# ScalarE copies the turned maximum between the copies of a projection piece, and the next group's products with themselves move to slots 9 and 11 of a transport stage

## The chip, the cores and the metric

One NeuronCore of one Trainium2 chip runs the whole program. The metric is the device time of one execution in microseconds (us), median of several runs. The engines are TensorE (PE in the rows; its weight loads are PEld), VectorE (DVE), ScalarE (ACT), GpSimd (POOL) and the DMA queues behind SyncE (SP). SBUF is the on-chip memory, PSUM the accumulators that TensorE writes.

## What is computed

The reference sends x (16 x 512 x 192) through five blocks, each added to the running rows `h`. The two that matter here are the self-attentions with 12 heads and 16 columns per head (`_L0_attn_ref` and the attention inside `_L0_ffn_ref`), and the transport attention `_L1_attn_ref`:

```python
# attention, for each of 16 batches of (pooled) 128 rows
q, k, v = split(x @ qkv_w.T + qkv_b)
attn = softmax(einsum('bhnd,bhmd->bhnm', q, k) * scale)
out = einsum('bhnm,bhmd->bhnd', attn, v)
...
# transport: a kernel of the products of normalised rows with themselves
qn = q / (norm(q) + 1e-08)
C = where(eye, 1000.0, 1.0 - einsum('bhnd,bhmd->bhnm', qn, qn))
log_K = -C / 0.1
for _ in range(10):
    log_u = log_marg - logsumexp(log_K + log_v[..., None, :], axis=-1)
    log_v = log_marg - logsumexp(log_K + log_u[..., :, None], axis=-2)
z = exp(log_u[..., :, None] + log_K + log_v[..., None, :])
z = where(eye, 1.0, z / max(z))
attn = softmax(z * scale); out = attn @ v
```

Ahead of these stand a windowed attention, behind them a mixture of experts and a quantised feed-forward block; the change does not touch them.

## The kernel before, in words

The program is written by hand, engine by engine: each engine has one function with its instructions in order, and semaphores (`wait_ge`, `then_inc`) tie them together. Nothing reorders them, so an instruction that waits holds up all that stand behind it on its engine.

**Attention (names with f_).** The two attentions are 32 units of 128 rows (`u`), four to a block. The loop over `u` has the same shape on each engine; in one turn it finishes unit `u` and starts unit `u + 1`. On TensorE (lines 1005 to 1024) a turn is: scores of `u + 1` (`f_scores`, L948); one of the next block's projection pieces or a value product (`f_qk_piece`, L919; `f_v_product`, L933); the output projection of `u - 1` (`f_project`, L992); the turn of the row maxima of `u + 1` (`f_turn_max`, L953); the turn of input rows (`f_turn_x`, L905); probabilities times values of `u` (`f_pv`, L982); then the turned scores of `u + 1` (`f_turned_scores`, L966 and L970), which start from the copied maximum and so wait for ScalarE. Where the turn had a piece, a value product follows.

A block of queries and keys takes three pieces, which go with the first three units of the block before (`f_piece_of`): the first piece has query columns, the second key columns, the third the rest of both. ScalarE brings a piece from PSUM to SBUF in `f_qk_out` (L1438 to L1450): four masked copies for the first piece (L1446), two copies for the second (L1443), two masked copies and one copy for the third (L1446, L1449). In its turn ScalarE has, in this order: the piece's copies or a value copy (`f_take_v`, L1454), the turned maximum (`f_max_out`, L1459), the input rows (`f_x_out`, L1431 or L1434), the exponentials (`f_exp`, L1465), and, with a piece, the value copy. VectorE takes the row maxima (L1783), normalises (L1645 to L1649) and adds residuals (L1796). Pieces, value products and their copies share one PSUM bank.

**Transport (names with t_).** Eight groups of two batches each make 20 half steps: 48 small products on TensorE (`t_half_step`, L1211), then a rescale on VectorE (`rescale`, L2018 to L2030) on which the group's next half step waits. A stage has 20 slots `p`; in stage `s` group `s` does its first ten half steps in every second slot and group `s - 1` its last ten in the others, the new group first in even stages and second in odd ones (`l1_slot`). Between the half steps each engine has work of other groups at fixed slots: TensorE spreads and applies the scales of group `s - 2` (slots 1, 2, 5, 12, 14: L1221, L1232, L1239, L1244) and turns and projects the output of group `s - 3` (slots 3, 4, 9, 11: L1259, L1268, L1276); VectorE multiplies the kernels (slots 3, 4, 6, 7, L2035), takes row maxima (slots 8 to 11, L2042, then L2046), the head maximum (slot 13, L2050 to L2052) and writes the output rows (slot 13, L2077 to L2083).

The kernel of the next group, `s + 1`, is made in the same stage. TensorE multiplies the rows with themselves, one batch at a time (`t_gram`, L1196); ScalarE takes the exponential twice, rounded and in full (`kernel_exp`, L1570); POOL clears the diagonals and subtracts to get the low part (`kernel_lo`, L726 and L730). The second product waits for the exponentials of the first, since both use the same four banks, and the first half step of the next stage waits for both low parts. `t_gram` also waits until VectorE's multiplications of slots 3 to 7 have read those banks.

Of the kernel before, what the change touches and what calls it, by code (L numbers as in the profile page):

```python
# [8 lines left out]
ACT = mybir.ActivationFunctionType  # L9
# [104 lines left out]
def build(nc, x, packed, w1, w2, out):  # L114
    with ExitStack() as ctx:
# [93 lines left out]
        f_q = [[f_take(2 * TB).rearrange("p (c n) -> p c n", c=2) for _ in range(2)] for _ in range(2)]  # L209
        f_k = [f_take(2 * TB).rearrange("p (c n) -> p c n", c=2) for _ in range(2)]  # L210
# [78 lines left out]
        def f_qk_bank(g):  # L289
            return ps[0][:, (3, 0, 1)[g] if g < 3 else 3, :]  # L290
# [481 lines left out]
        def _(pe):  # L772
# [411 lines left out]
            def t_gram(i):  # L1184
                pe.wait_ge(*after("a_qT", i + 1))
                if i == 0:
                    pe.wait_ge(*after("a_qT", B))
                    pe.wait_ge(*after("a_v", B // 2))
                else:
                    pe.wait_ge(*after("t_exp", i))  # L1190
                if i >= 6:
                    pe.wait_ge(*after("t_ku", 4 * (i // 2 - 2)))
                for g in range(GROUPS):
                    for j in range(4):
                        q = qT_all[32 * j:32 * j + HD, g, i * P:(i + 1) * P]
                        last = nc.tensor.matmul(ps[0][:, j, g * P:(g + 1) * P], q, q, start=True, stop=True)  # L1196
                last.then_inc(sem("t_gram"), 1)
# [82 lines left out]
            for stage in range(-1, L1_GROUPS + 3):  # L1280
                pre, post, done = group(stage + 1), group(stage - 2), group(stage - 3)
                for p in range(L1_STEPS):
                    if l1_slot(stage, p) in step_no:
                        t_half_step(*l1_slot(stage, p))
                    if post is not None:
                        if p == 1:
                            t_turn_u(post)
                        if p == 2:
                            t_u_rows(2 * post)
                        if p == 5:  # L1290
                            t_u_rows(2 * post + 1)
                        if p == 12:
                            t_turn_max(post)
                        if p == 14:
                            t_spread_max(post)
                    if done is not None:
                        if p == 3:
                            t_pv(2 * done)
                        if p == 4:
                            t_pv(2 * done + 1)  # L1300
                        if p == 9:
                            t_turn_o(done)
                        if p == 11:
                            t_project(done)
                    if pre is not None:
                        if p == 11:
                            t_gram(2 * pre)
                        if p == 13:
                            t_gram(2 * pre + 1)
            pe_turn_all(pe, "q")  # L1310

# [71 lines left out]
        def _(act):  # L1383
# [51 lines left out]
                                                bias=const("ln1_b")[:, c:c + 1], scale=const("ln1_g")[:, c:c + 1])  # L1435
                last.then_inc(sem("f_xT"), 1)

            def f_qk_out(g):  # L1438
                block, j = g // 3, g % 3
                act.wait_ge(sem("f_qk"), g + 1)  # L1440
                for rows, to, c in ((MAIN, MAIN, 0), (SIDE, SIDE_TO, 1)) if j < 2 else ((LAST, LAST, 1),):
                    if j == 1:
                        last = nc.scalar.activation(f_k[block % 2][to, c, :], f_qk_bank(g)[rows], ACT.Copy)  # L1443
                        continue
                    for par, mask in enumerate((f_even, f_odd)):
                        last = nc.scalar.activation(f_q[block % 2][par][to, c, :], f_qk_bank(g)[rows], ACT.Identity,  # L1446
                                                    bias=f_zero[rows], scale=mask[rows])
                if j == 2:
                    last = nc.scalar.activation(f_k[block % 2][LAST, 1, :], f_qk_bank(g)[64:P], ACT.Copy)  # L1449
                last.then_inc(sem("f_qkT"), 1)  # L1450
# [6 lines left out]
            def f_max_out(u):  # L1457
                act.wait_ge(sem("f_mturned"), u + 1)
                nc.scalar.activation(f_mT[u % 2], ps[0][0:HC, 0, 0:P // 2].bitcast(BF16),  # L1459
                                     ACT.Copy).then_inc(sem("f_mT"), 1)  # L1460
# [11 lines left out]
            for w in range(4):  # L1472
                f_take_v(w)
            for g in range(3):
                f_qk_out(g)
            for u in range(-1, U + 1):
                piece, ahead = f_piece_of(u), 0 <= u and u + V_AHEAD < U
                if piece is not None:
                    f_qk_out(piece)
                elif ahead:  # L1480
                    f_take_v(u + V_AHEAD)
                if u + 1 < U:
                    f_max_out(u + 1)
                if u + 9 < U:
                    f_x_out(u + 9)
                if u + 1 < U:
                    f_exp(u + 1)
                if piece is not None and ahead:
                    f_take_v(u + V_AHEAD)
# [805 lines left out]
```

## Time and profile before

| | |
|---|---|
| median of 3 runs | 1428.75 us (1426.06 to 1431.24) |
| profiled execution | 1426.64 us, its span 1424.8 us |
| PE busy | 1084.4 us (76%) |
| PEld busy | 855.1 us (60%) |
| DVE busy | 816.6 us (57%) |
| ACT busy | 498.2 us (35%) |
| POOL busy | 239.3 us (17%) |
| mean granted clock of TensorE | 0.83 of full speed |

The profile is that of one execution; its times start at the start of the span. An engine's busy share is a mean over stages with different limits, so the stretches around the change are read by themselves: attention lies between about 318 and 565 us, the transport stages between about 904 and 1300 us. In a row of the timeline the first number is the start and the second the time taken; `x3` counts merged instructions; the brackets at the end give the engine's idle time before and who ended it. The modelled ends of matmuls overlap the next start by some tenths.

### The profile page before, as it was taken

The page shows a single profiled execution, that of the slowest core. Times are in us where ns is not written, and L with a number is a line of the kernel's source. Part 1 is how long each engine was busy: PE and PEld are TensorE (multiplying, and loading weights), DVE is VectorE, ACT ScalarE, POOL GpSimd, SP SyncE. Part 2 cuts the span into 40 slices and gives each one's busy share as a digit, 9 for nine tenths or more (in the row PEclk, how much of TensorE's full clock was granted, in tenths as well). Part 3 has the DMA queues.
Part 4 walks back from the last instruction along what each step waited for, and adds up shares of the span by engine and source line. Part 5 has one row for each costly group of instructions (what it writes and reads, how often), then busy time and mean ns, then how long its engine had stood idle before and what let it go on. Part 6 is the DMA issues. An engine that isn't in the chain of part 4 may idle for free.

```text
span 1424.8 us, 41383 instructions
## 1 busy us (share of the span) xinstructions
PE 1084.4 (76%) x18016; PEld 855.1 (60%) x18016; DVE 816.6 (57%) x2088; ACT 498.2 (35%) x1062; POOL 239.3 (17%) x249
## 2 busy tenths in 40 slices
PE   5999999968999997636999706468988988853351
PEld 2666666645777776634777506367888888753130
DVE  3555555543676666442444337245777777646686
ACT  1444444434555552422444303311333232232130
POOL 3300000345000000071000071333333122000000
PEclk9999999987999998557999958659789798655565
DMA  7400000413000000131111120000000000000001
GB/s 240 124 24 24 24 24 24 113 51 99 4 2 2 2 1 2 50 120 51 51 52 54 41 80 4 1 3 4 4 4 4 4 4 4 3 1 1 0 0 44
DMA packets 33351, 47.83 MB, mean 34 GB/s; under 512 B 5187, under 2 KB 26134, under 8 KB 33046
## 3 DMA queue, kind: packets, MB, share of 16 engines
q1 hardware_dynamic: 30102, 38.89, 9.3%
q0 software_dynamic: 3072, 6.30, 1.5%
q8 instruction: 146, 2.39, 0.7%
q14 instruction: 31, 0.25, 0.1%
HBM read 32.76 MB, written 12.41 MB: 32 GB/s over the span
## 4 chain that ended last, share of the span: by engine, by line
PE 57%; DVE 17%; POOL 12%; ACT 9%; issue 3%; DMA 1%; POOLq 0%; ACTq 0%; DVEq 0%
PE ps L795 7%; PE ps L1211 7%; PE ps L1088 5%; PE ps L1113 4%; POOL big L726 3%; PE ps L800 3%; POOL big L730 3%; PE ps L919 3%; PE ps L970 3%; PE ps L816 2%; ACT big L1446 2%; PE ps L948 2%; POOL rows_dram L705 2%; PE ps L1259 2%; POOL big L713 2%
## 5 line engine op out<-in xcount | busy, mean ns | idle before, releaser
L1211 PE MATMUL ps<-big 128*128 128x32 bf16 x7680 | 218.1, 181 | 51.9 <-DVE big L2030 25.5
L1211 PEld LDWEIGHTS ps<-big 128*128 128x128 bf16 x7680 | 207.6, 99 | 63.6 <-DVE big L2030 29.6
L795 PE MATMUL ps<-big,consts 128*128 128x512 f32 x192 | 98.5, 639 | 14.0 <-DVE consts L1630 14.0
L1670 DVE TENSOR_REDUCE big<-ps 128x6 bf16<-128x1536 f32 x32 | 56.2, 1757 | 82.7 <-PE ps L816 82.7
L2018 DVE TENSOR_REDUCE big<-ps 128x24 f32<-128x48 f32 x160 | 32.8, 205 | 116.4 <-PE ps L1211 115.7
L726 POOL TENSOR_SCALAR_AFFINE_SELECT big<-big 128x1536 f32<-128x1536 f32 (+1 forms) x32 | 48.8, 1547 | 222.2 <-ACT big L1570 222.2
L1783 DVE TENSOR_REDUCE big<-ps 128x12 bf16<-128x1536 f32 x32 | 56.2, 1756 | 50.0 <-PE ps L948 50.0
L1570 ACT ACTIVATE big<-ps,neg_reg 128x1536 bf16<-128x1536 f32 (+1 forms) x32 | 47.5, 1536 | 96.2 <-PE ps L1196 96.2
L1088 PE MATMUL ps<-big 128*128 x390 | 71.3, 331 | 0.5 <-DVE big L1947 0.5
L1521 ACT ACTIVATE big<-ps 128x512 f32<-128x512 f32 x78 | 34.2, 488 | 106.0 <-PE ps L1088 106.0
L1584 ACT ACTIVATE big<-big 128x128 f32<-128x128 f32 x192 | 57.0, 388 | 38.7 <-DVE big L2059 38.7
L1961 DVE TENSOR_REDUCE big<-ps 128x192 f32<-128x384 f32 x39 | 21.7, 557 | 80.3 <-PE ps L1113 80.3
L1465 ACT ACTIVATE big<-ps 128x512 f32<-128x512 f32 x96 | 50.4, 598 | 46.6 <-PE ps L970 46.6
L795 PEld LDWEIGHTS ps<-big,consts 128*128 128x128 f32 x192 | 34.1, 197 | 53.1 <-issue 51.8
L1408 ACT ACTIVATE big<-ps 128x512 f32<-128x512 f32 x96 | 50.4, 598 | 44.3 <-PE ps L844 43.5
L1113 PE MATMUL ps<-big 128*128 x468 | 63.7, 286 | 1.4 <-DVE big L1954 1.4
L713 POOL DMA_INDIRECT big<-results_dram,consts x32 | 30.3, 947 | 175.6 <-DMA results_dram<-big 166.1
L1391 ACT ACTIVATE big<-big,f_sel 96x128 f32<-96x128 f32 (+2 forms) x96 | 41.8, 482 | 35.1 <-DVE big L1657 34.9
L800 PE MATMUL ps<-consts,big 128*128 128x192 f32 x256 | 49.4, 336 | 5.1 <-DVE big L1661 5.1
L1088 PEld LDWEIGHTS ps<-big 128*128 128x128 bf16 x390 | 37.2, 99 | 25.9 <-issue 2.1
L1113 PEld LDWEIGHTS ps<-big 128*128 128x128 bf16 x468 | 42.7, 98 | 14.7 <-issue 1.7
L674 POOL MEMSET big<- 128x768 bf16 x5 | 3.7, 737 | 279.0 <-DMA big<-w_dram 249.5
(363 smaller groups left out, 2312.2 us busy)
## 6 DMA issues: line engine op xcount, KB each, us to landing
big<-x_dram SPq DMA_DIRECT2D x16, 384.0 KB, 3.3
rows_dram<-big SPq DMA_DIRECT2D x1, 3744.0 KB, 13.4
big<-rows_dram SPq DMA_DIRECT2D x39, 96.0 KB, 2.0
results_dram<-big SPq DMA_DIRECT2D x39, 96.0 KB, 1.6
big<-w_dram SPq DMA_DIRECT2D x12, 288.0 KB, 3.6
big<-w_dram SPq DMA_DIRECT2D x16, 192.0 KB, 3.8
consts<-packed_dram SPq DMA_DIRECT2D x1, 2443.0 KB, 11.5
big<-w_dram SPq DMA_DIRECT2D x4, 576.0 KB, 7.0
```

The costliest lines, as they stand in the source:

```text
L713: nc.gpsimd.indirect_dma_start(out=taken[j], out_offset=None, in_=ys, in_offset=bass.IndirectOffsetOnAxis(ap=place_i[:, j % 2, j // 2:j // ...
L726: nc.gpsimd.affine_select(out=blocks, in_=blocks, compare_op=ALU.not_equal, fill=0.0, base=0, pattern=[[0, HEADS], [-1, P]], channel_multi ...
L795: last = nc.tensor.matmul(o, qk_weights(w, c, j), xT[:, c, :], start=(c == 0), stop=(c == 1))
L800: last = nc.tensor.matmul(o[:, t * C:(t + 1) * C], xT[:, c, at:at + P], w[:, c, 2 * C:3 * C], start=(c == 0), stop=(c == 1))
L1088: last = nc.tensor.matmul(m_hidden(half), side, e_at(expert, k * HIDDEN + cols.start, cols.stop - cols.start), start=(k == 0), stop=(k == ...
L1113: last = nc.tensor.matmul(o[:, 0:n], part[i % 2][:, cols], e_at(expert, at, n), start=(m == 0 and part is e_hi), stop=(m == HT - 1), skip_ ...
L1211: last = nc.tensor.matmul(sums_wide(g, k), kernel_part(i, part)[:, at:at + P], x, start=(part == 0), stop=(part == 1), skip_group_check=True)
L1408: nc.scalar.activation(f_pT[u % 2][:, r * TB:(r + 1) * TB], ps[1][:, r, :], ACT.Exp, scale=SCALE).then_inc(sem("tk_p"), 1)
L1465: nc.scalar.activation(f_pT[u % 2][:, r * TB:(r + 1) * TB], ps[1][:, r, :], ACT.Exp, scale=SCALE).then_inc(sem("f_p"), 1)
L1584: last = nc.scalar.activation(block, block, ACT.Exp, scale=l1_sv[:, at:at + 1])
L1670: nc.vector.tensor_reduce(f_mx[u % 2].rearrange("p (r n) -> p r n", r=GROUPS)[:, :, 0:2], ps[0][:, 0:3, :].rearrange("p r (a k) -> p r a k ...
L1783: nc.vector.tensor_reduce(f_mx[u % 2].rearrange("p (r n) -> p r n", r=GROUPS)[:, :, 0:4], ps[0][:, 0:3, :].rearrange("p b n -> p (b n)").r ...
```

## The change

On ScalarE `f_qk_out` is cut in two. `f_qk_begin` waits for the piece and makes its first copy, `f_qk_end` makes the others and signals that the piece is out. In a turn of the loop the copy of the turned maximum now stands between the two. On TensorE the two products of the next group move from slots 11 and 13 to slots 9 and 11 of a stage. The line numbers behind the edits move by up to 15.

```diff
                     if pre is not None:
+                        if p == 9:
+                            t_gram(2 * pre)
                         if p == 11:
-                            t_gram(2 * pre)
-                        if p == 13:
                             t_gram(2 * pre + 1)
...
-            def f_qk_out(g):
+            def f_qk_begin(g):
                 block, j = g // 3, g % 3
                 act.wait_ge(sem("f_qk"), g + 1)
-                for rows, to, c in ((MAIN, MAIN, 0), (SIDE, SIDE_TO, 1)) if j < 2 else ((LAST, LAST, 1),):
-                    if j == 1:
-                        last = nc.scalar.activation(f_k[block % 2][to, c, :], f_qk_bank(g)[rows], ACT.Copy)
-                        continue
+                if j == 1:
+                    nc.scalar.activation(f_k[block % 2][MAIN, 0, :], f_qk_bank(g)[MAIN], ACT.Copy)
+                    return
+                rows = MAIN if j == 0 else LAST
+                nc.scalar.activation(f_q[block % 2][0][rows, j // 2, :], f_qk_bank(g)[rows], ACT.Identity,
+                                     bias=f_zero[rows], scale=f_even[rows])
+
+            def f_qk_end(g):
+                block, j = g // 3, g % 3
+                if j == 1:
+                    last = nc.scalar.activation(f_k[block % 2][SIDE_TO, 1, :], f_qk_bank(g)[SIDE], ACT.Copy)
+                else:
+                    rows = MAIN if j == 0 else LAST
+                    last = nc.scalar.activation(f_q[block % 2][1][rows, j // 2, :], f_qk_bank(g)[rows], ACT.Identity,
+                                                bias=f_zero[rows], scale=f_odd[rows])
+                if j == 0:
                     for par, mask in enumerate((f_even, f_odd)):
-                        last = nc.scalar.activation(f_q[block % 2][par][to, c, :], f_qk_bank(g)[rows], ACT.Identity,
-                                                    bias=f_zero[rows], scale=mask[rows])
+                        last = nc.scalar.activation(f_q[block % 2][par][SIDE_TO, 1, :], f_qk_bank(g)[SIDE], ACT.Identity,
+                                                    bias=f_zero[SIDE], scale=mask[SIDE])
                 if j == 2:
                     last = nc.scalar.activation(f_k[block % 2][LAST, 1, :], f_qk_bank(g)[64:P], ACT.Copy)
                 last.then_inc(sem("f_qkT"), 1)
...
                 if piece is not None:
-                    f_qk_out(piece)
+                    f_qk_begin(piece)
                 elif ahead:
                     f_take_v(u + V_AHEAD)
                 if u + 1 < U:
                     f_max_out(u + 1)
+                if piece is not None:
+                    f_qk_end(piece)
```

ScalarE in attention, from the exponentials of one unit to the value copy of the next, a unit with a first piece in the second of the two attentions. Before (L1446 copies of the piece, L1459 the maximum, L1434 the input rows, L1465 exponentials, L1454 values):

```order
L1465 ACTIVATE big<-ps 128x512 x3
L1446 ACTIVATE big<-ps,f_sel 96x512 x2
L1446 ACTIVATE big<-ps,f_sel 32x512 x2
L1459 ACTIVATE big<-ps 96x128
L1434 ACTIVATE big<-ps,consts 96x128 x2
L1465 ACTIVATE big<-ps 128x512 x3
L1454 ACTIVATE big<-ps 128x12x16
```

And now (L1445, L1454 and L1458 copies of the piece, L1471 the maximum, L1477 exponentials, L1466 values):

```order
L1477 ACTIVATE big<-ps 128x512 x3
L1445 ACTIVATE big<-ps,f_sel 96x512
L1471 ACTIVATE big<-ps 96x128
L1454 ACTIVATE big<-ps,f_sel 96x512
L1458 ACTIVATE big<-ps,f_sel 32x512 x2
L1434 ACTIVATE big<-ps,consts 96x128 x2
L1477 ACTIVATE big<-ps 128x512 x3
L1466 ACTIVATE big<-ps 128x12x16
```

The copy of the maximum has moved ahead of three of the four copies; all else keeps its place.

TensorE in a transport stage with output work (stages 3 to 6), from slot 8 to slot 15; a half step is 48 records of L1211, L1196 is one product, L1268 the turn and L1276 the projection of the output, L1239 and L1244 the turn and the spread of maxima:

```order
 L1211 MATMUL ps<-big 128x32 x192
 L1268 MATMUL ps<-ident,big 96x128 x4
+L1196 MATMUL ps<-big 128x128 x12
 L1211 MATMUL ps<-big 128x32 x96
 L1276 MATMUL ps<-consts,big 128x192 x4
```

```order
 L1211 MATMUL ps<-big 128x32 x48
 L1239 MATMUL ps<-ident,big 24x128
-L1211 MATMUL ps<-big 128x32 x48
-L1196 MATMUL ps<-big 128x128 x12
-L1211 MATMUL ps<-big 128x32 x48
+L1211 MATMUL ps<-big 128x32 x96
 L1244 MATMUL ps<-big,ones 128x24
```

The product behind slot 9's turn is new, the one behind slot 13 is gone; the one behind the projection of slot 11 stays in its place, but is now the second batch's and no longer the first's.

## Rows read from the trace of the kernel before

**Rows 1.** Timeline of one unit with a first piece: TensorE, ScalarE, VectorE's row maxima.
```profile
397.45 2.89 ACT L1446 ACTIVATE big<-ps,f_sel 96x512 f32<-96x512 f32 x4 [1.21 <-PE ps L919]
398.23 0.22 PE L953 MATMUL ps<-identb,big 128*96 128x128 bf16 x1
...
400.37 0.27 ACT L1459 ACTIVATE big<-ps 96x128 bf16<-96x128 bf16 x1
400.66 0.80 ACT L1434 ACTIVATE big<-ps,consts 96x128 f32<-96x128 f32 x2
...
400.69 0.23 PE L966 MATMUL ps<-big,f_sel 32*128 32x128 bf16 x3 [1.24 <-ACT big L1459]
...
402.13 0.92 PE L933 MATMUL ps<-consts,big 128*128 128x192 f32 x4
402.26 1.57 ACT L1465 ACTIVATE big<-ps 128x512 f32<-128x512 f32 x3 [0.80 <-PE ps L970]
402.98 1.17 PE L948 MATMUL ps<-big 32*128 32x128 f32 x24
403.71 0.35 ACT L1454 ACTIVATE big<-ps 128x192 f32<-128x192 f32 x1
404.21 1.96 PE L919 MATMUL ps<-big,consts 128*128 128x512 f32 x4
404.27 1.76 DVE L1783 TENSOR_REDUCE big<-ps 128x12 bf16<-128x1536 f32 x1 [1.25 <-PE ps L948]
```

**Rows 2.** Waits in attention, 318 to 560 us: total us, times, longest us.
```profile
PE ps L966 <- ACT big L1459: 12.5, 14, 1.8
```

**Rows 3.** Timeline of TensorE: turned scores of the first, a third-piece and the last first-piece unit.
```profile
338.69 0.23 PE L966 MATMUL ps<-big,f_sel 32*128 32x128 bf16 x3 [1.84 <-ACT big L1459]
...
416.04 0.23 PE L966 MATMUL ps<-big,f_sel 32*128 32x128 bf16 x3 [0.39 <-ACT big L1459]
...
519.75 0.23 PE L966 MATMUL ps<-big,f_sel 32*128 32x128 bf16 x3 [1.46 <-ACT big L1459]
```

**Rows 4.** Waits in the transport stages, 900 to 1300 us: total us, times, longest.
```profile
PE ps L1211 <- POOL big L730: 21.8, 8, 10.9
```

**Rows 5.** Timeline of TensorE: a step of stage 0, starts of stages 2, 4, 5.
```profile
950.36 1.47 PE L1211 MATMUL ps<-big 128*128 128x32 bf16 x48 [1.14 <-DVE big L2030]
...
984.55 2.73 PE L1211 MATMUL ps<-big 128*128 128x32 bf16 x96 [3.19 <-POOL big L730]
...
1062.06 2.67 PE L1211 MATMUL ps<-big 128*128 128x32 bf16 x96 [1.98 <-POOL big L730]
...
1102.82 1.37 PE L1211 MATMUL ps<-big 128*128 128x32 bf16 x48 [0.82 <-POOL big L730]
```

**Rows 6.** Timeline of stage 4: slots 10 and 11, both products, exponentials, POOL, slot 16.
```profile
1081.91 2.71 PE L1211 MATMUL ps<-big 128*128 128x32 bf16 x96
...
1085.95 0.95 PE L1196 MATMUL ps<-big 16*128 16x128 f32 x24
...
1086.97 2.97 ACT L1570 ACTIVATE big<-ps,neg_reg 128x1536 bf16<-128x1536 f32 x2 [4.22 <-PE ps L1196]
...
1090.01 3.05 POOL L726 TENSOR_SCALAR_AFFINE_SELECT big<-big 128x1536 f32<-128x1536 f32 x2 [28.01 <-ACT big L1570]
1090.04 0.95 PE L1196 MATMUL ps<-big 16*128 16x128 f32 x24 [0.48 <-issue]
...
1095.12 3.98 PE L1211 MATMUL ps<-big 128*128 128x32 bf16 x144 [1.21 <-DVE big L2030]
```

**Rows 7.** Two lines of VectorE: xcount, duration ns min/median/max, first and last start us.
```profile
L2081 DVE TENSOR_TENSOR hs<-hs,big x8: 557/974/1392, 1051.3 to 1293.9; 128x384 f32<-128x384 f32 x8
...
L2083 DVE BATCH_NORM_STATS2 allstats<-hs x16: 341/352/362, 1052.8 to 1294.8; 128x6 f32<-128x192 f32 x16
```

**Rows 8.** Stretches of attention: us, busy (x) of PE, PEld, DVE, ACT, POOL, granted clock, DMA share, GB/s.
```profile
340.00:370.00 30.00, 29.48 (x376) 21.90 (x370) 15.98 (x27) 14.28 (x30) 7.93 (x12) 0.89 0.20 61
...
430.00:460.00 30.00, 29.16 (x400) 22.23 (x400) 20.33 (x51) 16.52 (x37) 0.00 (x0) 0.94 0.01 2
```

More of the change, by code:

```diff
@@ L1474, in _ @@
             for g in range(3):
-                f_qk_out(g)
+                f_qk_begin(g)
+                f_qk_end(g)
             for u in range(-1, U + 1):
```

## The prediction

> **What bounds the kernel now.** The core runs a chain of stages, and the two that the change touches lie one behind the other: the second and third attention (about 318 to 565 us) and the transport stages (904 to 1300 us). I read first the waits of each stretch, then the timeline of one unit or stage, and ask who is late and what the others do meanwhile.
>
> In attention TensorE is the busy engine. All it ever waits for ScalarE's copy of the turned maximum is 12.5 us, in 14 places [rows 2]. They are of two kinds: the seven units with a first piece (query, four copies of 0.72 us) wait between 1.24 and 1.84, the seven with a third piece (three copies) about 0.4 [rows 3]; the seven second pieces (two copies) cost nothing. In the timeline of a first-piece unit [rows 1] one sees why: the maximum is turned at 398.45 (398.23 + 0.22), but ScalarE is inside the four copies from 397.45 to 400.34, copies the maximum from 400.37, and the turned scores start at 400.69, 1.24 after TensorE was free (399.45).
>
> In the transport stages TensorE waits for POOL's low part of the next group's kernel at the start of each stage, 21.8 us in eight places [rows 4]; 10.9 of it is the very first, which no slot can move since both products stand ahead of all steps there. The other seven make 10.9 together. They are uneven [rows 5]: 3.19 into stage 2, 1.98 into stage 4 and as much into 6, where the new group steps first, 0.82 into 5 and about as much into 7, where it steps second. The chain behind such a wait [rows 6]: first product at 1085.95, exponentials from 1086.97, POOL from 1090.01 without a gap to 1102.76, TensorE at 1102.82 [rows 5]. POOL runs without a gap, so only the first of the two products sets when it ends.
>
> **Part one, ScalarE's order.** No instruction is added; the copy of the maximum (0.27) moves ahead of three, one or two copies of the piece. Third piece: the maximum's copy then ends before TensorE is free, and what is put behind it (two copies of at most 0.72, then the input copies) ends before the scores that the exponentials need. The whole wait goes: 7 x 0.4, 2.9 of the 12.5 us.
>
> First piece, worked through with the durations of [rows 1]: first copy to 398.17, maximum 398.48 to 398.75, scores from 399.45 (1.24 earlier) to 400.89 (their length is 402.13 - 400.69 = 1.44). ScalarE's other three copies end at 400.92, so the value product, which writes the bank they read, starts at 400.97; 0.85 later the next scores, which with 1.23 end at 403.05. But ScalarE now has three copies and two input copies (0.80) between the maximum and the exponentials: these start at 401.74 instead of 402.26, end after 1.45 at 403.19, and the value copy behind them at 403.54. The next key product, at 404.21 before, waits for that copy (same bank) and starts at 403.59. So of 1.24 only 0.6 comes back: ScalarE is late next. This holds for the four units with two input copies: 2.4. One unit has an input copy of 0.37 instead (the same sum gives 1.05), one has none and a wait of 1.46 [rows 3] (1.15), and in the one with 1.84 TensorE is at half clock, so that ScalarE keeps up (1.8). First pieces: 6.4; part one: 9.3 us.
>
> VectorE bears it: it idled 1.25 before the maxima that follow.
>
> **Part two, slots 9 and 11 for 11 and 13.** The same matmuls, in other places. In stage 4 the first product goes to 1081.91, behind slot 9's turn, 4.0 earlier [rows 6], so POOL would end at 1098.7 instead of 1102.8: no boundary of this kind waits for it any more. What it costs: before, one product (0.9) stood ahead of slot 12 and one between 13 and 14, with 0.48 of waiting for the exponentials. Now both stand ahead of slot 12, so slots 12 and 13 start 0.9 later. The second product's 0.9 + 0.48 between 13 and 14 go, but they bought nothing: at slot 16 TensorE waits 1.21 for VectorE [rows 6], which after slot 13's rescale does the head maximum and the output rows without a pause. That row of work starts 0.9 later and slot 16 with it. So stages 3 to 6, which have output work, gain their wait less 0.9: 1.1, -0.1, 1.1, -0.1, together 2.0.
>
> Stage 1 has no such work. The product moves by two half steps (2.6 [rows 6], the row of 96), POOL ends 2.6 earlier, and of 3.19 there remain 0.6: 2.6 gained. The two boundaries left (into stages 1 and 3) have 2.2 of the 10.9; into stage 1 one group is alone and TensorE idles 1.14 ahead of every step anyway [rows 5], so I take 1.0 for both. Part two: 5.6 us. Its bounds: nothing, if VectorE's lateness eats each wait (and below that, by the rival on VectorE), and 10.9 if it costs nothing. The wait on the transports that the products carry is met: slot 9's half step needs VectorE's slot 7, and the last transport (0.7) follows at once.
>
> **Sum.** 9.3 + 5.6 = 15 us. The profiled execution took 1426.64 (span 1424.8), which makes 1411.6; it is 2.1 under the median of the runs shown (1428.75), so the forecast is 1413.7.
>
> **The rivals.**
> *ScalarE sets the pace in first-piece units.* If the exponentials and the value copy end no earlier than before, these units give nothing and only third pieces (2.9) and part two count: 8.5, 1420.2. For it: the forecast already leaves 0.6 of 1.24. Against: the four copies' order does not change their sum, and the 0.8 of idle time that ScalarE had before the exponentials [rows 1] is now used.
>
> *VectorE waits for POOL.* A product of two SBUF inputs on VectorE (L2081) takes 0.56 with POOL idle and 1.39 with POOL's selects running [rows 7]. POOL's work now starts around slot 11, and one such product (row maxima times v, slot 11, L2046) falls beside it; the turn of the maxima and slot 13 follow it. Held to the end of a select (1.5, half of the two in [rows 6]) in five stages it costs 7.5, part two becomes -2, and the time 1421.4. I expect some 0.2 of it a stage, since slot 12's rescale is late anyway.
>
> *More than the waits.* The granted clock was 0.89 over 340 to 370 and 0.94 over 430 to 460 [rows 8]; between its two levels, 1.2 and 2.4 GHz, that is 6.6 and 3.6 us at the lower one, each behind a first-piece wait, and work done at twice the speed would take half of it: up to 5 us. If these stretches go, or part two's 0.9 is hidden (4 x 0.9), the gain is 19 to 24: 1405 to 1410. Against: five like waits of 1.24 left the clock at its higher level.
>
> *Slower.* The row maxima of slots 8 to 11 (four a stage, read from SBUF) now partly run beside POOL. If reductions were held as the product of two inputs is, up to three operations a stage would wait, each for a select of 1.5: 4.6 in five stages, 23 us, against 15: 1437. It decides from 3 us a stage. Statistics from SBUF, an operation of one input, take 0.34 to 0.36 in all stages [rows 7], beside POOL or not, which speaks against it; no row shows a reduction from SBUF beside POOL. The Trainium skill, page "SBUF — State Buffer", section "Who interferes with whom", says that on trn2 a tensor_reduce never contends with GpSimd; by that the 23 us fall away and the sum stays, without it they remain possible. No run here shows it yet.
>
> *The change does nothing*: the maximum is not ready earlier, or the products wait for their own semaphores. The rows show the maximum turned 1.9 before its copy, so I give it little: 1428.75.
>
> **How the numbers follow.** Forecast 0.60 (its own range 1409 to 1418); ScalarE 0.14; more 0.13; VectorE 0.08; slower 0.03; nothing 0.02. About 0.3% (4.3 us) is what a measurement of this kernel tells from no change. Faster: the first three and three quarters of the VectorE case, whose worst end stays within 4.3 us: 0.93, taken as 0.91 for what I have not seen; within: 0.06; slower: 0.03. The range runs from the rival with more (1404.5) to the ScalarE and VectorE cases (1421.5).
>
> **What would show it.** In attention: the waits for the maximum's copy gone in all 14 units; in first-piece units a new wait of some 0.5 us of the next key product, released by the value copy, and the exponentials about 0.5 earlier against the unit's start. In transport: the waits for POOL reduced to about 0.6 into stage 2 besides the first 10.9; slots 12 and 13 some 0.9 later within stages 3 to 6, slot 16's wait for VectorE longer. Wrong if part one brings under 5 or over 13 us, if row maxima take over 1 us, or if the time of stages 3 to 6 grows.

## The result, and the profile after

The changed kernel took 1404.65 us (median of 4 runs, 1404.28 to 1405.69), the kernel before 1428.85 beside it (4 runs, 1426.06 to 1431.24). The ratio of the two is 0.983, 95% interval 0.981 to 0.985. The gain is 24.2 us where 15 was forecast. The time lies at the very end of the range (1404.5), in the rival "more than the waits". The profiled execution took 1405.69 with a span of 1403.9; against the span before (1424.8) that is 20.9 us: 14.6 in attention, 5.8 in transport, 0.5 elsewhere. The medians add 3.3, since the execution profiled before lay 2.2 under its median and this one lies 1.0 above.

The page's shares and chain of the changed kernel:

```profile
PE 1077.7 (77%) x17997; PEld 852.0 (61%) x18016; DVE 822.9 (59%) x2088; ACT 498.9 (36%) x1062; POOL 239.8 (17%) x249
...
PE 61%; DVE 20%; ACT 8%; POOL 7%; issue 4%; DMA 1%; ACTq 0%; POOLq 0%; DVEq 0%
```

ACT and POOL are as busy as before. PE is busy 6.7 us less with the same instructions, which already says that some of them ran faster (the trace lacks 19 of the 18016 records, some 1 us by their mean length). DVE is busy 6.3 us more, also with the same instructions: some were held. Both are followed below. (Line numbers behind the edit are 15 higher: L1459 is now L1471, L1465 is L1477, L2046 is L2061, L2052 is L2067, L2081 is L2096.)

**Attention.** The waits of TensorE, total us, times, longest, 318 to 545 us:

```profile
...
PE ps L919 <- ACT big L1466: 2.0, 4, 0.5
...
PE ps L933 <- ACT big L1458: 0.7, 2, 0.4
```

The whole view has no wait for the maximum's copy (L1471) any more: the wait of [rows 2] is gone, 14 of 14. The forecast wait of the next key product for the value copy (L919 from L1466) is there four times, 0.50 each. The timeline of the unit that answers to [rows 1]:

```profile
390.88 0.78 ACT L1445 ACTIVATE big<-ps,f_sel 96x512 f32<-96x512 f32 x1 [1.21 <-PE ps L919]
...
391.65 0.22 PE L953 MATMUL ps<-identb,big 128*96 128x128 bf16 x1
...
391.91 0.27 ACT L1471 ACTIVATE big<-ps 96x128 bf16<-96x128 bf16 x1 [0.25 <-PE ps L953]
...
392.81 0.23 PE L966 MATMUL ps<-big,f_sel 32*128 32x128 bf16 x3
...
395.02 1.55 ACT L1477 ACTIVATE big<-ps 128x512 f32<-128x512 f32 x3
...
396.93 1.96 PE L919 MATMUL ps<-big,consts 128*128 128x512 f32 x4 [0.50 <-ACT big L1466]
```

The maximum is copied at 391.91, between the first and the second copy of the piece, and the turned scores start at 392.81 without a wait. From the turn of the maximum to the next key product it is now 5.28 (391.65 to 396.93), before 5.98 (398.23 to 404.21): 0.70, where the forecast had 0.62.

The attention, from the first turn of a maximum to the last, took 229.54 us before and 214.92 now: 14.6 gained, where the sum had 9.3. Part of that is clock, as the windows that answer to [rows 8] show (the clock is the third number from the end):

```profile
340.00:370.00 30.00, 29.56 (x422) 22.14 (x419) 22.61 (x43) 16.44 (x35) 8.90 (x13) 1.00 0.21 61
430.00:460.00 30.00, 29.26 (x429) 22.34 (x428) 23.04 (x59) 18.48 (x40) 0.00 (x0) 1.00 0.01 2
```

Before they stood at 0.89 and 0.94: the half clock (1.2 GHz) behind the first and the fourth first-piece unit is not there.

**Transport.** TensorE's waits, 890 to 1290 us:

```profile
PE ps L1211 <- DVE big L2045: 25.8, 28, 1.8
PE ps L1211 <- POOL big L730: 11.4, 2, 10.9
PE ps L1244 <- DVE big L2067: 9.5, 8, 1.9
```

The waits for POOL [rows 4] have gone from eight to two: the first (10.9), and 0.51 into stage 2 where 0.6 was forecast. But the third line has no counterpart in the forecast. It is TensorE's wait for the last step of the head maximum, and before it was a third as long:

```profile
PE ps L1244 <- DVE big L2052: 3.1, 3, 1.7
```

Stage 4 shows what part of it is:

```profile
1066.35 3.05 POOL L726 TENSOR_SCALAR_AFFINE_SELECT big<-big 128x1536 f32<-128x1536 f32 x2 [28.73 <-ACT big L1585]
...
1067.59 0.94 DVE L2057 TENSOR_REDUCE big<-big 128x6 f32<-128x768 f32 x1
...
1068.56 0.88 DVE L2061 TENSOR_TENSOR big<-big 128x24 f32<-128x24 f32 x1
...
1072.68 1.59 DVE L2067 TENSOR_SCALAR big<-ident,big 24x24 f32<-24x24 f32 x1
1072.70 3.05 POOL L726 TENSOR_SCALAR_AFFINE_SELECT big<-big 128x1536 f32<-128x1536 f32 x2
...
1074.32 0.62 PE L1244 MATMUL ps<-big,ones 24*128 24x24 f32 x2 [1.90 <-DVE big L2067]
...
1074.76 1.39 DVE L2096 TENSOR_TENSOR hs<-hs,big 128x384 f32<-128x384 f32 x1
...
1077.81 4.07 PE L1211 MATMUL ps<-big 128*128 128x32 bf16 x144 [1.48 <-DVE big L2045]
```

POOL's two batches now run while VectorE does its statistics. L2061 (row maxima times v) takes 0.88 and took 0.18 before. L2067, a tiny diagonal of 24 x 24, takes 1.59: it ends (1074.27) where POOL's first select ends (1072.70 and half of the 3.05 for two). L2096 (the output rows) takes 1.39, as it did in four stages before [rows 7]. The row maxima (L2057) stay at 0.94 beside the select. The three lines over the eight stages, and what they sum to:

```profile
L2061 DVE TENSOR_TENSOR big<-big x8: 182/642/880, 989.2 to 1253.7; 128x24 f32<-128x24 f32 x8
...
L2067 DVE TENSOR_SCALAR big<-ident,big x8: 225/279/1587, 992.8 to 1254.8; 24x24 f32<-24x24 f32 x8
...
L2096 DVE TENSOR_TENSOR hs<-hs,big x8: 558/976/1497, 1033.3 to 1273.8; 128x384 f32<-128x384 f32 x8
```

Added over the stages, the three took 13.3 us before (1.46, 4.04, 7.80) and 17.9 now (4.47, 5.55, 7.91): VectorE is held 4.6 longer. The rise lies in the first two lines; the output rows were held as long before. The diagonal was held before too, but elsewhere: 1.18 in stage 2, where it now takes 0.23, and 0.53 to 0.56 in stages 3 to 6.

From the first product to slot 1 of the last stage with a spread, the transport took 352.7 us before and 346.8 now: 5.8, next to the 5.6 of the forecast. The next section shows that this agreement is partly luck.

### The profile page after: what moved, and what is told of

It is laid out like the page before. It is cut to its first block, busy times and chain, and to the rows that moved or that the text cites. A ratio compares the mean times of both kernels' runs of the same rounds, so it can differ in the third digit from the quotient of the medians.

```text
span 1403.9 us, 41364 instructions
## 1 busy us (share of the span) xinstructions
PE 1077.7 (77%) x17997; PEld 852.0 (61%) x18016; DVE 822.9 (59%) x2088; ACT 498.9 (36%) x1062; POOL 239.8 (17%) x249
## 4 chain that ended last, share of the span: by engine, by line
PE 61%; DVE 20%; ACT 8%; POOL 7%; issue 4%; DMA 1%; ACTq 0%; POOLq 0%; DVEq 0%
PE ps L1211 10%; PE ps L795 7%; PE ps L1088 5%; PE ps L1113 4%; PE ps L800 3%; PE ps L919 3%; PE ps L816 3%; POOL rows_dram L705 2%; PE ps L992 2%; PE ps L970 2%; POOL big L713 2%; PE ps L1259 2%; PE ps L948 2%; PE ps L1099 2%; PE ps L933 2%
## 5 line engine op out<-in xcount | busy, mean ns | idle before, releaser
L1211 PE MATMUL ps<-big 128*128 128x32 bf16 x7680 | 215.6, 181 | 41.7 <-DVE big L2045 25.8
L1211 PEld LDWEIGHTS ps<-big 128*128 128x128 bf16 x7680 | 205.8, 99 | 52.2 <-DVE big L2045 29.2
L1088 PE MATMUL ps<-big 128*128 x371 | 67.7, 330 | 1.8 <-DVE big L1962 0.9
L1113 PE MATMUL ps<-big 128*128 x468 | 63.7, 286 | 1.4 <-DVE big L1969 1.4
L1477 ACT ACTIVATE big<-ps 128x512 f32<-128x512 f32 x96 | 50.3, 596 | 28.9 <-PE ps L970 28.5
L1113 PEld LDWEIGHTS ps<-big 128*128 128x128 bf16 x468 | 42.7, 98 | 14.7 <-issue 1.7
## 6 DMA issues: line engine op xcount, KB each, us to landing
consts<-packed_dram SPq DMA_DIRECT2D x1, 2443.0 KB, 11.1
```

Source lines behind the costliest of these rows:

```text
L1088: last = nc.tensor.matmul(m_hidden(half), side, e_at(expert, k * HIDDEN + cols.start, cols.stop - cols.start), start=(k == 0), stop=(k == ...
L1113: last = nc.tensor.matmul(o[:, 0:n], part[i % 2][:, cols], e_at(expert, at, n), start=(m == 0 and part is e_hi), stop=(m == HT - 1), skip_ ...
L1211: last = nc.tensor.matmul(sums_wide(g, k), kernel_part(i, part)[:, at:at + P], x, start=(part == 0), stop=(part == 1), skip_group_check=True)
L1477: nc.scalar.activation(f_pT[u % 2][:, r * TB:(r + 1) * TB], ps[1][:, r, :], ACT.Exp, scale=SCALE).then_inc(sem("f_p"), 1)
```

## The experiments

The theory behind them: what the two waits cost is understood, part one got its surplus from clock, and part two was held back by VectorE waiting for POOL. The rivals: part one's cost was misjudged, and TensorE's own order set part two. Diffs are against the changed kernel unless said. The gain of each version is taken against the kernel before, run on the same chip. On the three chips of these runs the kernel before had medians of 1429.43, 1427.02 and 1426.27, against 1428.85 beside the changed kernel, so a difference between medians of different chips can be off by 2 to 3 us.

**1. The two parts apart.** The new order of ScalarE with the old slots:

```diff
-                        if p == 9:
+                        if p == 11:
                             t_gram(2 * pre)
-                        if p == 11:
+                        if p == 13:
                             t_gram(2 * pre + 1)
```

> Only ScalarE's new order; the products stay in slots 11 and 13. Theory: the 24 us are a sum of parts, and ScalarE's order has more than the 9.3 forecast for it since two stretches of half clock behind first-piece waits go with the waits (340 to 346 and 432 to 435 us in the trace before). Then 1412 to 1414, the waits for the maximum's copy gone, no half clock between 336 and 545 us, and the seven waits for POOL in the transport stages as before (10.9 us without the first). Rival: the surplus comes from the slots, or only from both edits together; then 1418 to 1420.

Measured 1415.61 (1407.51 to 1417.45), ratio 0.990 (0.988 to 0.992): between theory and rival. The trace has what the theory asked for, no wait for the maximum's copy, no half clock between 337 and 540 us and the waits for POOL about as before (11.5 us without the first). The other half, the kernel before with the two slots alone (the diff of the slots read the other way, ScalarE as before):

> Only the products in slots 9 and 11; ScalarE's order as before. Theory: 6 us, 1422 to 1424; attention as before, its 12.5 us of waits and both stretches of half clock (340 to 346, 432 to 435) there again, since the waits set them. Rival on the clock: the stretches came by chance, and this trace has them elsewhere or not at all. Rival on the surplus: 1415 to 1418, if the slots hold it.

Measured 1416.59 (1412.47 to 1417.93), ratio 0.991 (0.989 to 0.993): the theory's 1422 to 1424 missed, the rival on the surplus met. So the parts bring 14.7 and 13.3 us (1.03% and 0.93% of 1428); together 28, the change itself 23.9 by its ratio. They add up to within what such medians carry, and each is worth more than it was given (9.3 and 5.6). What part two gains differs with the execution. Its span of the transport (counted as above) was 342.1, 343.0, 345.6, 342.1 and 341.5 in five other versions with slots 9 and 11, against 352.7 and 352.6 in the two with 11 and 13; the changed kernel's 346.8 is the longest with these slots. What differs is single stages. Stages 3 to 6 of the kernel before (from slot 1 to slot 1), then of the changed one, then stages 3 and 5 of the kernel with the slots alone; the clock is the third number from the end:

```profile
1024.21:1064.66 40.45, 35.53 (x1148) 33.79 (x1146) 29.76 (x100) 14.03 (x30) 12.57 (x8) 0.90 0.02 4
1064.66:1104.12 39.46, 35.83 (x1148) 33.98 (x1146) 29.78 (x100) 14.03 (x30) 12.59 (x8) 0.89 0.02 4
1104.12:1148.49 44.37, 39.32 (x1149) 37.33 (x1146) 29.81 (x100) 14.03 (x30) 12.57 (x8) 0.73 0.02 4
1148.49:1187.61 39.12, 35.36 (x1148) 33.57 (x1145) 29.73 (x100) 14.04 (x30) 12.58 (x8) 0.91 0.02 4
```

```profile
1003.02:1044.48 41.46, 37.12 (x1148) 34.97 (x1146) 31.26 (x101) 14.36 (x32) 12.60 (x8) 0.84 0.02 4
1044.48:1085.97 41.49, 36.94 (x1148) 34.89 (x1145) 31.49 (x100) 14.04 (x30) 12.59 (x8) 0.79 0.02 4
1085.97:1126.02 40.05, 36.39 (x1148) 34.27 (x1145) 30.27 (x101) 14.04 (x30) 12.73 (x8) 0.87 0.02 4
1126.02:1167.40 41.38, 36.94 (x1149) 34.89 (x1146) 31.29 (x100) 14.02 (x30) 12.59 (x8) 0.84 0.01 4
```

```profile
1016.36:1057.82 41.46, 37.00 (x1149) 34.85 (x1146) 31.34 (x101) 14.36 (x32) 12.58 (x8) 0.84 0.02 4
...
1097.70:1136.64 38.94, 35.12 (x1149) 33.19 (x1146) 30.16 (x101) 14.05 (x31) 12.72 (x8) 0.91 0.02 4
```

Stage 5 before stood at 0.73 and took about 5 us more than its neighbours; at equal clock (0.91) a stage is 39.12 before and 38.94 with the new slots. By this pair the new slots give next to nothing in such a stage.

The long stages with the new slots are those in which the diagonal is held. With the slots alone it was held once, in stage 3:

```profile
L2052 DVE TENSOR_SCALAR big<-ident,big x8: 225/225/1447, 1006.1 to 1263.9; 24x24 f32<-24x24 f32 x8
```

In the changed kernel it took 1.33, 1.59, 0.33 and 1.40 in stages 3 to 6. Over the six traces with slots 9 and 11 and POOL as in the changed kernel it was held (1.33 to 1.59) in 11 of 24 such stages, which took 41.4 to 41.6 us; in the other 13 it took 0.23 to 0.34, and they took 38.7 to 40.1. The granted clock was 0.79 to 0.84 in the former and 0.83 to 0.96 in the latter, so hold and lower clock come together; which brings which, these rows don't separate.

**2. Is it the wait or the clock in attention?** The old order of the copies, for the first unit with a first piece alone:

```diff
                     f_qk_begin(piece)
+                    if piece == 3:
+                        f_qk_end(piece)
...
-                if piece is not None:
+                if piece is not None and piece != 3:
                     f_qk_end(piece)
```

> The changed kernel, with ScalarE's old order (all four copies ahead of the maximum) in the first of the seven first-piece units alone. Theory: a wait of that length lets TensorE's clock fall, and the stretch at half clock from 340 to 346 us returns with it: 1.8 of wait and 2.7 of slower matmuls, 1409. Rival: the stretch came from the low clock ahead of it and is gone by chance: 1.8 alone, 1406 to 1407, no half clock between 337 and 540 us.

Measured 1408.01 (1403.34 to 1408.37), ratio 0.987 (0.985 to 0.989). In the traced execution the unit took 9.72 instead of 8.29, so the wait by itself costs 1.43. In the kernel before the same unit took 12.86, with half clock behind it; here the wait is there and the clock is not down, so one such wait does not always bring half clock. The same edit with `piece % 3 == 0`, all seven first pieces:

> The changed kernel with the old ScalarE order in all seven first-piece units; third and second pieces keep the new one, slots 9 and 11. The attention of the changed kernel gained 11.2 us in these units (4.57, 1.12, 0.69, 2.15, 0.70, 0.69, 1.25). Theory that half clock follows the waits of several units: all 11.2 go, 1415 to 1416, with at least one half-clock stretch behind a first-piece wait. Rival, the stretches were there by chance: the waits alone, 1.43 for the first unit as measured with that unit alone in the old order, 0.70 for the fourth, together 6.6, 1411, and no half-clock between 337 and 540 us.

Measured 1408.93 (1406.79 to 1416.49), ratio 0.990 (0.987 to 0.992). Two of the six executions took 1416, about what the theory said, the other four 1407 to 1410; the one traced was the shortest. And with `piece % 3 == 2`, the third pieces:

> The changed kernel with the old ScalarE order in the seven third-piece units alone. The units gained 0.47 six times and 0.69 once in the changed kernel, 3.5 together: 1408, with waits for the maximum's copy of 0.39 in seven places and no half-clock between 337 and 540 us. Rival, the short waits bring half clock too: 1410 or more, with such a stretch behind a third-piece wait.

Measured 1406.46 (1401.31 to 1410.72), ratio 0.987 (0.985 to 0.989). The medians are too wide for 3 us, but the units can be read one by one in the traces. With first pieces in the old order the seven units took 62.2 against 55.6 us: 6.6 (forecast 6.4). With third pieces in the old order they took 3.5 more (forecast 2.9). And the waits were there at full clock (waits, then windows, of the version with all first pieces in the old order):

```profile
PE ps L966 <- ACT big L1471: 9.8, 7, 2.2
```

```profile
340.00:370.00 30.00, 28.58 (x419) 21.80 (x420) 19.94 (x42) 16.84 (x36) 7.31 (x10) 1.00 0.21 61
430.00:460.00 30.00, 28.58 (x407) 21.76 (x406) 21.55 (x53) 18.10 (x38) 0.00 (x0) 1.00 0.01 2
```

So by the waits alone part one is 10.1, and the rest of the 14.6 is half clock: the first unit 3.1 more (12.86 - 9.72), the fourth 1.5 (10.2 - 8.75). The kernel with the slots alone, whose ScalarE has the old order, had such stretches too, behind the first and the last first-piece unit:

```profile
336.00:348.00 12.00, 10.10 (x95) 7.13 (x84) 4.11 (x7) 5.46 (x11) 10.53 (x17) 0.72 0.03 5
...
518.00:530.00 12.00, 12.00 (x137) 8.64 (x135) 4.50 (x9) 3.45 (x8) 0.00 (x0) 0.72 0.00 1
```

Every stretch between 337 and 540 us, in all twelve traces (four stretches behind 22 such waits), lies behind a first-piece wait, and none of the eight versions without that wait has one; yet two versions with the wait show none. In these traces the stretch never came without the wait, and the wait was not enough. The two traces without a stretch are of the shortest of five and of six executions, so the longer ones may have had one; that was not traced. What else it takes is open: the half clock ahead of the first unit ended at 336.2 and 335.6 in the two traces with a stretch behind that unit, and at 333.4 and 333.6 in the two without, which may matter and was not tried. It says nothing of the stretches behind the fourth and the last unit.

**3. Who is late in the transport.** The second product two slots later, so that POOL's second batch falls behind VectorE's statistics:

```diff
-                        if p == 11:
+                        if p == 13:
                             t_gram(2 * pre + 1)
```

> ScalarE's new order, first product in slot 9, the second in slot 13 instead of 11. Theory: POOL's chain is set by the first product alone, and the second ahead of slot 12 delays slots 12 and 13, VectorE's head maximum and output rows behind them, and sets POOL's second selects beside the head maximum's last step, which waits 1.6 us for them; with it back in slot 13 stages 3 to 6 gain 1 to 2 us each: 1397 to 1401. Rival: VectorE is late by then whatever the slot, and in slot 13 the product takes as much from TensorE as ahead of 12: 1404 to 1406.

Measured 1395.62 (1394.79 to 1396.46), ratio 0.976 (0.975 to 0.978), 9 us under the changed kernel and somewhat more than the theory's 1397 to 1401. Its stage 4 and its windows of stages 4 to 6:

```profile
1070.21 0.33 DVE L2067 TENSOR_SCALAR big<-ident,big 24x24 f32<-24x24 f32 x1
...
1070.93 0.56 DVE L2096 TENSOR_TENSOR hs<-hs,big 128x384 f32<-128x384 f32 x1
...
1072.75 3.05 POOL L726 TENSOR_SCALAR_AFFINE_SELECT big<-big 128x1536 f32<-128x1536 f32 x2 [2.23 <-ACT big L1585]
1073.15 4.00 PE L1211 MATMUL ps<-big 128*128 128x32 bf16 x144 [0.59 <-DVE big L2045]
```

```profile
1043.48:1081.16 37.68, 34.77 (x1148) 33.14 (x1146) 29.15 (x100) 13.96 (x30) 12.45 (x8) 0.95 0.02 4
1081.16:1119.22 38.06, 34.88 (x1148) 33.16 (x1145) 29.18 (x101) 14.11 (x31) 12.45 (x8) 0.96 0.02 4
1119.22:1156.93 37.71, 34.78 (x1149) 33.16 (x1146) 29.16 (x100) 13.99 (x30) 12.46 (x8) 0.95 0.02 4
```

The diagonal takes 0.33 and the output rows 0.56, since the select starts after both. The three lines sum to 11.1 instead of 17.9, and each of these stages is shorter than its counterpart in either kernel, at a higher clock. But this moves a product on TensorE too. The next two runs separate that. First TensorE exactly as changed, and only POOL told to wait in stages 3 to 6 until VectorE's statistics and output rows are done:

```diff
                 kernel_lo(2 * g)
                 first_x(g)
+                if g >= 4:
+                    pool.wait_ge(*after("n5_mv", 2 * (g - 4) + 1))
                 kernel_lo(2 * g + 1)
```

> The changed kernel with both products where they are (9 and 11); POOL alone waits, in stages 3 to 6, ahead of its second batch until VectorE has written the stage's output rows. Theory on the port: the cost of slot 11 lies in POOL's second selects beside the head maximum's last step (1.33 to 1.59 in three stages, 0.23 alone) and the output row sum (1.39, alone 0.56); with POOL held back both fall to what they take alone, and 5 to 7 us go: 1398 to 1400. Rival on TensorE: the cost is that slots 12 and 13 start later behind two products, which this leaves as it is: 1404 to 1405.

Measured 1394.43 (1391.82 to 1395.72), ratio 0.977 (0.975 to 0.979): as good as the later slot, with no instruction of TensorE moved, and better than the theory's 1398 to 1400. In this version L2061 is L2063 and L2067 is L2069:

```profile
L2063 DVE TENSOR_TENSOR big<-big x8: 182/640/886, 987.6 to 1241.2; 128x24 f32<-128x24 f32 x8
...
L2069 DVE TENSOR_SCALAR big<-ident,big x8: 225/226/346, 991.2 to 1242.3; 24x24 f32<-24x24 f32 x8
```

The gain lies where POOL's wait acts: stages 3 to 6 take 153.0 us instead of 164.4, the rest of the transport differs by 0.3 in sum. VectorE's three lines fall from 17.9 to 11.0 us in sum, by the diagonal (3.4) and the output rows (3.5). L2061 is held as before (4.42 against 4.47), so the gain does not come from it. Of the 11.4 us, 6.9 is held time; the rest comes with a higher clock in these stages (0.83 to 0.95 instead of 0.79 to 0.87) and was not separated. Of TensorE's wait for the diagonal, 9.5 us in the changed kernel, 6.0 stays.

Then the opposite: with the second product at 13 the first at 10 instead of 9, so that POOL's first batch reaches the statistics (this version also has the value copy of group 4 below, and is compared with the last one there):

```diff
-                        if p == 9:
+                        if p == 10:
                             t_gram(2 * pre)
-                        if p == 11:
+                        if p == 13:
                             t_gram(2 * pre + 1)
```

> As the run with slots 9 and 13 and the value copy between, but the first product in slot 10. TensorE has as much to do ahead of slots 12 and 13 as there. Theory on the port: POOL's first batch starts 1.3 us later, its subtraction then ends some 1.5 us behind the start of the head maximum's last step and holds it, and more of the wait into stage 2 is left: 4 to 8 us slower than that run. Rival on TensorE alone: 1 to 2 us slower at most, by stage 2's wait.

Measured 1402.51 (1399.67 to 1403.47), ratio 0.983 (0.981 to 0.985), 11.3 us more than the same with slot 9 (the theory said 4 to 8). Its row of the diagonal, and one of stage 4 with POOL's subtraction ahead of it:

```profile
L2067 DVE TENSOR_SCALAR big<-ident,big x8: 225/1818/1840, 991.1 to 1248.3; 24x24 f32<-24x24 f32 x8
```

```profile
1067.80 3.11 POOL L730 TENSOR_TENSOR big<-big 128x1536 bf16<-128x1536 f32 x1
...
1069.25 1.84 DVE L2067 TENSOR_SCALAR big<-ident,big 24x24 f32<-24x24 f32 x1
```

It ends at 1071.09, POOL's subtraction at 1070.91. This run is a weaker proof than the one before: of the 9.6 us by which its transport is longer in the traces (345.5 against 336.0), only 4.2 lies in stages 2 to 6, where the diagonal is held; 3.9 lies ahead of them, where the waits for POOL into stages 1 and 2 are 1.5 longer, and 1.5 behind. The run with POOL's wait shows by itself that what POOL does beside VectorE's last steps sets the time in stages 3 to 6, with TensorE's order as it was.

**4. The value copy between the exponentials.** The forecast said that in first-piece units ScalarE is late next, by the value copy behind the exponentials. The cure: that copy between the second and the third exponential of a unit with a piece.

```diff
-            def f_exp(u):
+            def f_exp(u, take=None):
...
+                    if r == 2 and take is not None:
+                        f_take_v(take)
...
-                    f_exp(u + 1)
-                if piece is not None and ahead:
-                    f_take_v(u + V_AHEAD)
+                    f_exp(u + 1, u + V_AHEAD if piece is not None and ahead else None)
```

> The changed kernel, with the value copy of a unit that has a piece between the second and third of its three exponentials instead of behind them. Theory: in first-piece units ScalarE is late next, and the next key product waits 0.50 us for that copy; the wait goes in the four units that have it: about 2 us, 1402 to 1403. Rival: the wait only moves to what comes behind (the third exponential 0.35 later, the next piece's copies): 1404 to 1406.

Measured 1399.97 (1397.32 to 1402.48), ratio 0.980 (0.978 to 0.981), more than the theory's 1402 to 1403. The wait of L919 for the value copy is gone, the four first-piece units that had it take 7.56 instead of 8.05, the seven with a second piece 0.1 less each, and the attention 212.0 instead of 214.9: 2.9 us. The rest of the 4.7 between the medians is not this edit's as far as is shown: the traced transport took 343.0 instead of 346.8, with the diagonal held in two stages instead of three. With slots 9 and 13:

> Slots 9 and 13 and the value copy between the exponentials, both with ScalarE's new order. They act in stages that lie apart, so if each gain is what the single runs showed (9.0 and 4.7 us under the changed kernel's 1404.65), 1391. If part of the 4.7 was the clock's chance in later stages (its attention shortened by 3.8 from the first mark to the last, 0.9 of it ahead of any changed unit), 1392 to 1394.

Measured 1391.22 (1390.73 to 1392.36), ratio 0.975 (0.973 to 0.977): the best of all, 35.8 us under the kernel before on that chip (1427.02), against the 24.2 that the changed kernel gained.

## Why the prediction was right in sign and short in size

**Part one, by the waits: right.** Third pieces were given 2.9 and are worth 3.5 (0.47 a unit where the wait was 0.39; the 0.08 more is not explained). First pieces were given 6.4 and are worth 6.6. The mechanism is the one written down: of 1.24 about 0.6 comes back (0.70), and the next key product waits 0.5 for the value copy. The unit with the longest wait was given 1.8 and is worth 1.43.

**Part one, by the clock: the term left out of the sum.** "If these stretches go" stood under a rival with up to 5 us, against it that like waits left the clock alone. The stretches went, 4.6 us in the profiled executions. The argument against was miscounted (of the five waits of 1.24 one, the fourth unit's, was followed by half clock; those that were not are four of 1.24 and one of 1.46), and it did not bear on the forecast: the question was whether a stretch can stay once no wait is left. The trace before has none between 337 and 540 us that doesn't stand behind such a wait. So the sum should have had part of it, though not every execution has such stretches to lose, as the second group of runs shows.

**Part two: right sum in this execution, wrong terms.** The waits for POOL went as forecast. The boundaries into stages 1 and 3 were given 1.0 of their 2.2, because TensorE idles ahead of every step there anyway; the one into stage 2 was given 2.6. The stretch up to stage 2's slot 1 is 4.5 shorter (82.86 to 78.37) and stage 2 itself 2.4 (37.0 to 34.65): 6.9 where 3.6 was forecast. Ahead of stage 2 the waits that went make 4.35 of the 4.5 (1.67 into stage 1 and 2.68 into stage 2), so the wait into stage 1 came back whole. In stage 2 the wait into stage 3 was 0.48, and the diagonal, held there before, gave back 0.95. These stretches are also a little closer to full clock (0.66 to 0.68, 0.76 to 0.80); what that is worth was not separated. Stages 3 to 6 were given 2.0: they took 163.4 before and 164.4 now in the profiled executions, in the other versions with these slots 158.9 to 164.5, the longer the more often the diagonal was held. So the sum came out by luck: 3.3 too little ahead of stage 3 and 3.0 too much behind it.

**VectorE's hold: the step that failed.** The forecast priced one operation, the row maxima times v (L2046, now L2061), at "some 0.2 of it a stage", since slot 12's rescale is late anyway. That operation is held 3.0 longer in all, but no run shows a cost of this: it is held as long in the two versions that are 9 to 10 us faster. What the forecast put at nothing is the diagonal (L2067), which had itself varied between 0.23 and 1.18 before: it is held 1.5 longer in all, in the path of TensorE's next step, and it marks the long stages. Held time rose by 4.6, between the forecast's 1 and the rival's 7.5, and stages 3 to 6 lost 1.0 where 2.0 was to be gained. With POOL held back the change is worth 33 instead of 24 (2.28% of 1428 against 1.67%); part of that is not the forecast's error, since 3.3 us of the hold on the output rows, which goes there too, was in the kernel before.

**The slower rival: refuted.** It asked for row maxima of over 1 us beside POOL's selects. They took 0.94 throughout, beside them or not. The Trainium skill, page "SBUF — State Buffer", section "Who interferes with whom", says that on trn2 a tensor_reduce never contends with GpSimd, and that a VectorE instruction with two SBUF inputs does with one that reads SBUF; here both halves hold, with 0.94 for the first and 0.88 to 1.50 in place of 0.18 and 0.56 for the second. "ScalarE sets the pace" and "does nothing" fell with the first trace.

## What to carry to other kernels

When work of GpSimd is moved, list every VectorE operation that could be held there: here products of two SBUF inputs and the diagonal, a 24 x 24 operation on SBUF operands, but not the row maxima. Ask of each whether TensorE waits for it next, and price those at up to a whole GpSimd instruction: the diagonal took as long as a 128 x 1536 select. Taking a wait away on TensorE can give back more than the wait where rows show half clock behind it, but which execution has it varies, so read such gains unit by unit and not from one median. And when one wait is removed, look at what is late next: the value copy here was the next cheap step.

## What was not expected of the hardware

How long a held operation of VectorE lasted was set by the end of the GpSimd instruction that was running, not by its own size: the diagonal took 0.23 alone, and when held it ended 0.03 behind the end of a select of 1.55 (1.33 to 1.59 long) or 0.18 behind the end of a subtraction of 3.1 (1.80 to 1.84 long). The output rows, 0.56 alone, ended 0.41 behind the end of the select that held them. The diagonal was held even where its start is recorded 0.02 ahead of the select's (1072.68 and 1072.70); where it started 0.06 ahead, it was not. And like waits of TensorE at one place (2.21 in two versions, 1.84 and 1.90 in two others) were followed by half clock in some traces and not in others: the shorter were followed by it, the longer were not.
